# Causal attention in twelve slots per group of heads, with two probability buffers and a mask added by matmuls

### What is the reference?

```python
x = x + _L1_attn_ref(_layernorm(x, axis=-1), ...)

kqv = x @ W_kqv + b_kqv
k, q, v = jnp.split(kqv, 3, axis=-1)          # each (b, s, 16, 16)
attn = jnp.einsum('bqhd,bkhd->bhqk', q, k) * (1.0 / jnp.sqrt(jnp.float32(D)))
bias = slopes[:, None, None] * jnp.tril(rel)  # rel = j - i
bias = jnp.where(j > i, NEG_INF, bias)
attn = jax.nn.softmax(attn + bias[None], axis=-1)
y = jnp.einsum('bhqk,bkhd->bqhd', attn, v).reshape(b, s, e)
return y @ W_proj + b_proj
```

### What does the change do?

TensorE, ScalarE and VectorE go through each group in twelve slots, one unit of scores by key in each. The twelve units by query of the next group are put into the first eight slots, its maxima are turned in slot 9, and the outputs of the group before, the projections and the head turns get slots of their own. The probabilities have two buffers. The high and low parts have one buffer for both halves, and some constants share memory with later tiles. The mask rows and the GpSimd selects go; after each score by key, a matmul of the identity with a 128x128 tile of 0 and -1e30 adds the mask to the diagonal tile. DVE's normalising is done one group later.

```diff
+    SCORES_AT = (1, 2, 1, 2, 1, 2, 1, 2, 0, 0, 0, 0)
+    TURN_AT, OUTPUTS_AT, KEPT_AT, TURN_OUTPUTS_AT = 9, 3, 7, 11
...
-        prob = sb("prob", [P, GH, HEAD_COLS])
+        prob = sb("prob", [P, 2, GH, HEAD_COLS])
...
-        hi, lo = sb("hi", [P, 2, KT, S], F32R), sb("lo", [P, 2, KT, S], F32R)
+        hi, lo = sb("hi", [P, 2, S], F32R), sb("lo", [P, 2, S], F32R)
...
             def score_by_key(b, gr, u):
...
                 for t, off in K_UNITS[u % 3]:
-                    last = pe.matmul(st_ps[:, u % 2, off:off + S - t * P], ks[:, head, t * P:(t + 1) * P], qs[:, head, t * P:],
-                                     start=True, stop=True)
+                    pe.matmul(st_ps[:, u % 2, off:off + S - t * P], ks[0:ROWS, head, t * P:(t + 1) * P], qs[0:ROWS, head, t * P:],
+                              start=True, stop=False)
+                    last = pe.matmul(st_ps[:, u % 2, off:off + P], ident_r[:, :], causalT[:, :], start=False, stop=True)
...
             def outputs(b, gr, t):
...
-                    pe.wait_ge(masked, GH * (n + 1))
+                    pe.wait_ge(exp_done, UNITS * (n + 1))
...
             def body(b, nxt, _):
...
+                    scored = 0
                     for u in range(UNITS):
+                        for _ in range(SCORES_AT[u] if following[0] is not None else 0):
+                            score_by_query(*following, scored)
+                            scored += 1
+                        if u == TURN_AT and following[0] is not None:
+                            turn_maxima(*following)
+                        if OUTPUTS_AT <= u < OUTPUTS_AT + TB and (gr or not first):
+                            outputs(*before, u - OUTPUTS_AT)
+                        if gr == 0 and u in (0, 1, 8, 10):
+                            project_v(b, (0, 1, 8, 10).index(u))
+                        if gr == 1 and nxt is not None:
+                            if u == 0:
+                                norm.tensor(nxt, free=[(v_kept, 2 * b + 2)])
+                            if u in (2, 8):
+                                project_qk(nxt, (2, 8).index(u))
+                        if gr == 2 and not first:
+                            if u == 0:
+                                turn_heads(b - 1, nxt)
+                            if u in (2, 7, 8, 10):
+                                project_out(b - 1, (2, 7, 8, 10).index(u))
+                        if gr == 3 and nxt is not None and u in (0, 8):
+                            project_qk(nxt, 2 + (0, 8).index(u))
+                        if u == TURN_OUTPUTS_AT and (gr or not first):
+                            turn_outputs(*before)
                         score_by_key(b, gr, u)
-                        if u + AHEAD < UNITS:
-                            ahead(u + AHEAD)
...
# GpSimd
-            def mask(b, gr):
...
-                for h in range(GH):
-                    wait_apart(pool, exp_done, UNITS * n + 3 * h + 3, (ready, READY))
-                    below(prob[:, h, 0:2 * BANK].rearrange("p (u q) -> p u q", u=2)[:, :, 0:P])
-                    below(prob[:, h, 2 * BANK - P:2 * BANK + P].rearrange("p (u q) -> p u q", u=2)).then_inc(masked, 1)
...
# ScalarE
-            def exponentials(b, gr):
+            def exponential(b, gr, u):
...
-                after(act, o_done, n)
...
+                if u == 0:
+                    after(act, o_done, n - 1)
...
# VectorE
+                    maxima_ahead(0, 1, 2)
+                    if gr >= 2 or not first:
+                        normalise(*two_before)
+                    maxima_ahead(3, 4)
...
+                    maxima_ahead(*range(5, UNITS))
...
+                    if ahead[0] is not None:
+                        low_maxima(*ahead)
```

More of the change, by code:

```diff
@@ L1672, in spread_half, with place_maxima @@
                     for dst, src in ((qs, (hi, lo)[part % 2][:, 0]), (ks, (hi, lo)[part // 2][:, 1])):
-                        sp.dma_start(dst[rows, heads, :].bitcast(F32), src[:, half, :].bitcast(F32)).then_inc(spread[half], 16)
+                        sp.dma_start(dst[rows, heads, :].bitcast(F32), src.bitcast(F32)).then_inc(spread[half], 16)
+            def place_maxima(b, gr):
+                sp.wait_ge(m_low, b * G + gr + 1)
+                for i, part in enumerate((m_hi, m_lo)):
+                    sp.dma_start(qs[ROW_M + i:ROW_M + i + 1, gr * GH:(gr + 1) * GH, :].rearrange("o h (t q) -> o (h t) q", t=TB).bitcast(F32),
+                                 part[:, gr % 2, :].bitcast(F32)).then_inc(m_placed[gr], 16)
             spread_half(0, 0)
+            spread_half(0, 1)
+            place_maxima(0, 0)
             def body(b, nxt, _):
+                first = isinstance(b, int) and b == 0
                 for gr in range(G):
[L1680 to L1685, removed]
+                    if gr == 0 and not first:
+                        sp.wait_ge(exp_done, UNITS * G * b)
                         spread_half(b, 1)
                     if gr == 2 and nxt is not None:
+                        sp.wait_ge(exp_done, UNITS * (G * b + 2))
                         spread_half(nxt, 0)
+                    if gr < G - 1:
+                        place_maxima(b, gr + 1)
+                    elif nxt is not None:
+                        place_maxima(nxt, 0)
             over_sequences_ahead(sp, body)
@@ L1722, in _ @@
[L1722 to L1727, removed]
+            pool.wait_ge(ready, 4)
@@ L1740, in _ @@
             pool.memset(causal[:, :], 0.0).then_inc(ready, 1)
-            pool.wait_ge(ready, READY - 2)
+            pool.memset(causalT_f[:, :], 0.0).then_inc(ready, 1)
+            pool.wait_ge(ready, READY - 3)
+            pool.affine_select(out=causalT_f[:, :], in_=causalT_f[:, :], compare_op=ALU.is_ge, fill=NEG, base=0,
+                               pattern=[[1, P]], channel_multiplier=-1).then_inc(ready, 1)
             pool.memset(v[:, :, :, HD:HD + 1], 1.0).then_inc(ready, 1)
@@ L1748, in _ @@
                 gather(1, t)
+            norm.gpsimd(1)
             pool.wait_ge(x_done, 2)
             def body(b, nxt, following):
[L1753 to L1769, removed]
+                for gr in range(G):
+                    if gr == 0 and following is not None:
+                        stage(following)
+                        gather(following, 0)
+                    if gr == 1 and following is not None:
+                        gather(following, 2)
+                    if gr == 2:
+                        pool.wait_ge(norm.rows_done, b * TB + TB)
+                        xb = g.x[:, bass.ds(b * TB, TB), :]
+                        pool.tensor_tensor(xb, xb, b_out[:, :].unsqueeze(1).broadcast_to([P, TB, D]), ALU.add).then_inc(x_biased, 1)
+                    if gr < 2 and following is not None:
+                        gather(following, 2 * gr + 1)
+                    if gr == 3 and following is not None:
+                        norm.gpsimd(following)
             over_sequences_ahead(pool, body)
@@ L1776, in project_qk @@
                     pe.wait_ge(norm.columns_done, b + 1)
-                if i >= 2:
-                    pe.wait_ge(qk_lo, 4 * b + i - 1)
+                if isinstance(b, int) and b == 0 and i >= 2:
+                    pe.wait_ge(qk_lo, i - 1)
+                elif i >= 2:
+                    pe.wait_ge(x_done, 2 * b + i - 3)
                 for k in range(KT):
@@ L1783, in project_v @@
             def project_v(b, t):
-                if t == 0:
-                    pe.wait_ge(qk_lo, 4 * b + 4)
-                    after(pe, x_done, 2 * b)
+                if t % 2 == 0:
+                    pe.wait_ge(qk_lo, 4 * b + 3 + t // 2)
                 for k in range(KT):
@@ L1806, in turn_maxima @@
                 pe.wait_ge(max_done, UNITS * (n + 1))
-                after(pe, o_normed, n - 1)
+                after(pe, o_normed, n - 2)
                 pe.transpose(m_ps[0:GH * TB, 0:P], most[:, gr % 2].rearrange("p h t -> p (h t)"), g.ident[:, :]).then_inc(m_turned, 1)
@@ L1836, in turn_outputs @@
                 pe.wait_ge(o_kept, n + 1)
-                after(pe, m_low, min(n + 2, B * G) if isinstance(n, int) else n + 2)
+                pe.wait_ge(m_low, min(n + 3, B * G) if isinstance(n, int) else n + 3)
                 after(pe, o_normed, n)
@@ L1880, in body @@
                     following = (b, gr + 1) if gr < G - 1 else (nxt, 0)
[L1882 to L1912, removed]
-                        output(2, 3)
-                        ahead(3)
-                        if nxt is not None:
-                            project_qk(nxt, 0)
-                        ahead(4)
-                        if nxt is not None:
-                            project_qk(nxt, 1)
@@ L1964, in high_qk @@
                 act.wait_ge(qk_done, 4 * b + i + 1)
-                if i % 2 == 0:
-                    after(act, spread[i // 2], SPREAD * b)
-                act.activation(hi[:, i % 2, i // 2, :], work[:, i % 2, :], ACT.Identity,
```

(103 more changed lines are left out.)

113 lines of the change are left out of this document (43 added, 70 removed).

### What does the profiler show before the change?

The page is one execution under the profiler, slowest core; times in us unless marked ns, Lnnn a source line. Parts: engine busy times, 40 slices in busy tenths (PEclk is TensorE's granted clock), DMA queues, the critical chain, the costliest instruction groups (busy, mean ns, idle before and its releaser), DMA issues. The chain is left out here.

```text
span 2802.4 us, 36128 instructions
## 1 busy us (share of the span) xinstructions
PE 2360.9 (84%) x10514; PEld 1651.6 (59%) x10515; DVE 1208.9 (43%) x3389; ACT 681.6 (24%) x1269; POOL 551.1 (20%) x748
## 2 busy tenths in 40 slices
PE   5887677650799957898899987989899999999998
PEld 3554344350577734555555555777677777777776
DVE  3442788661233345656665543544322222222234
ACT  1221233310111122444444441211122222222211
POOL 1110333227000032333333220010620000000043
PEclk9997899855899977878887778987999999999999
DMA  6000000032122213333332210005311011011033
GB/s 212 0 0 19 0 1 0 31 144 104 58 65 64 64 58 80 77 77 76 72 76 59 49 32 19 4 32 182 142 53 34 30 34 34 30 34 34 25 91 94
DMA packets 122391, 160.27 MB, mean 57 GB/s; under 512 B 21106, under 2 KB 90546, under 8 KB 122034
## 3 DMA queue, kind: packets, MB, share of 16 engines
q1 hardware_dynamic: 110002, 125.53, 15.9%
q0 software_dynamic: 12288, 33.57, 3.8%
HBM read 75.68 MB, written 49.28 MB: 45 GB/s over the span
## 5 line engine op out<-in xcount | busy, mean ns | idle before, releaser
L1437 PE MATMUL e_up_ps<-e_wgu,e_xT 128*128 x1152 | 344.9, 452 | 0.0
L2051 DVE CUSTOM_DVE_ANT_0 a_s_ps<-a_s_ps,a_causal 128x512 f32<-128x512 f32 (+3 forms) x512 | 242.5, 512 | 227.7 <-PE a_s_ps L1800 209.8
L1543 DVE TENSOR_TENSOR e_h<-e_act_g,e_up_ps 128x344 f32<-128x344 f32 x208 | 106.6, 512 | 490.6 <-PE e_ht_ps L1444 405.6
L1437 PEld LDWEIGHTS e_up_ps<-e_wgu,e_xT 128*128 128x128 f32 x1152 | 218.9, 190 | 103.7
L1470 ACT ACTIVATE e_act_g<-e_up_ps 128x344 f32<-128x344 f32 x208 | 95.2, 458 | 695.5 <-DVE e_h L1543 381.0
L1800 PE MATMUL a_s_ps<-a_ks,a_qs 68*128 68x512 f32 (+3 forms) x512 | 202.4, 445 | 48.0 <-DVE a_most L2051 35.4
L1982 ACT ACTIVATE a_prob<-a_st_ps 128x512 f32<-128x512 f32 (+1 forms) x384 | 189.4, 525 | 109.9 <-PE a_st_ps L1817 108.6
L1817 PE MATMUL a_st_ps<-a_qs,a_ks 128*128 128x512 f32 (+3 forms) x512 | 180.7, 422 | 22.1 <-ACT a_prob L1982 19.8
L1453 PE MATMUL e_y_ps<-e_wd,e_hT 128*128 x864 | 198.4, 379 | 0.0
L1392 POOL DMA_INDIRECT e_wgu<-slots_y,slot x64 | 61.1, 955 | 662.0 <-DMA slots_y<-e_y 608.5
L1800 PEld LDWEIGHTS a_s_ps<-a_ks,a_qs 68*128 68x128 f32 x512 | 108.2, 228 | 126.7 <-DVE a_most L2051 70.2
(11 more groups left out here) (384 smaller groups left out, 3819.6 us busy)
## 6 DMA issues: line engine op xcount, KB each, us to landing
e_xin<-slots_x SPq DMA_DIRECT2D x144, 128.0 KB, 2.0
slots_y<-e_y SPq DMA_DIRECT2D x144, 128.0 KB, 1.7
slots_x<-zero_row SPq DMA_DIRECT2D x1, 9216.0 KB, 27.0
e_w<-in_L_ffn_w SPq DMA_DIRECT2D x16, 512.0 KB, 9.8
a_qs<-a_hi SPq DMA_DIRECT2D x32, 256.0 KB, 4.9
a_ks<-a_hi SPq DMA_DIRECT2D x32, 256.0 KB, 4.6
a_qs<-a_lo SPq DMA_DIRECT2D x32, 256.0 KB, 6.2
a_ks<-a_lo SPq DMA_DIRECT2D x32, 256.0 KB, 7.3
```

The costliest lines, as they stand in the source:

```text
L1437: last = pe.matmul(up_ps[:, 2 * half_ + u_, 0:H], xT[:, j, k * P:(k + 1) * P], up[:, k, u_, half_ * H:(half_ + 1) * H], start=k == 0, stop ...
L1543: dve.tensor_tensor(h[:, half_ * H:(half_ + 1) * H], act_g[:, :], up_ps[:, 2 * half_ + 1, 0:H], ALU.mult).then_inc(h_kept, 1)
L2051: last = dve.tensor_tensor_reduce(s_ps[:, u % 2, off:off + cols], s_ps[:, u % 2, off:off + cols], causal[:, S - cols:], 1.0, -3.0e38, ALU. ...
```

### How long did it take before?

| what | before |
|---|---|
| time, median of 3 | 2802.5 us |
| profiled execution: time, span | 2804.12 us, 2802.4 us |
| mean granted TensorE clock | 0.884 |
| matmuls of the scores by key (L1817), first to last start | 1089.5 to 1675.5 us, x512 |
| scores by query (L1800) | 1072.1 to 1657.7 us, x512 |
| whole span, PE / DVE / ACT / POOL busy | 2360.9 / 1208.9 / 681.6 / 551.1 us |

### What was predicted before the run?

A loop of VectorE's work, the maxima's turn, issues and a landing was taken to bound each group: 14 to 15 us, 16 with stalls, against 18.3. Over 32 groups 74 us saved, so 2730 us, range 2665 to 2800.

### What happened to the run time?

Slower: a run takes 3.9% more time than it did.

The kernel after takes 2905.2 us (median of ten runs, 2898.9 to 2925.2) against 2799.2 us before: a ratio of 1.0393, interval [1.0366, 1.0421]. It is 3.9% slower, about 110 us. The profiled execution took 2932.76 us, more than any of these ten, so differences of its trace (2931.0 - 2802.4 = 128.6 us) are somewhat larger than those of the medians.

The account below looks back on a forecast made before the run.

Parts of the forecast that it names:

- Step 1: New group of heads: loop of VectorE's own work 11.3 us, maxima turn 1 us, issues and landing 1.9 us; 16 us with stalls.
- Step 2: This stage: no engine is the plain limit; TensorE's 90% busy time is largely matmul latency, and the order costs.
- Step 3: Old group of 19.2 us: first score by key starts 9.4 us in, and all twelve crowd into the last 8 us.
- Step 4: Mask matmuls in the new groups: 16 a group come onto the path, 0.13 us each, 2.1 us of TensorE.
- Step 5: Outside the group estimate: no term for the hardware loop's turn; nothing added for the shorter set-up or the end.
- The strongest other way that the prediction named: TensorE nearly full at clock 0.83: 512 masks add 67 us, spreading wins nothing, 2870 us; slower had chance 0.16.

### Why was the prediction wrong?

The prediction said 2730 us, with 2665 to 2800 us as range; the kernel takes 2905 us. It judged that spreading TensorE's work over twelve slots would shorten a group of heads from 18.3 to 16 us. A group takes 22.3 us on average (714.7 / 32).

**The main cause.** In the new order TensorE's own pace is on the path of every slot, the change adds 512 matmuls there, and for about half of the stage TensorE runs at 1.2 GHz. Of the 128.7 us by which the stage grew, 105.0 are busy time of TensorE. By undoing one part at a time: without the 512 mask matmuls the kernel took 2845 us, 71 us less, and with the stage's hardware loop written out 2868 us, 43 us less. Together these would be about the whole loss of 110 us, but they were not taken away in one kernel, and such gains need not add: moving a DMA burst away from the loop's turn gave 15 us alone and nothing once the masks were out. With that burst moved and the masks out, the new order was still 1.3% slower than the old one.

What the clock has in it can be estimated from the traces, as it can't be set. The stage has about 370 us at 1.2 GHz (2 x 0.26 x 714.7) and had about 235 us (2 x 0.20 x 586.0). In the new order a us at the lower level costs 0.44 us, so up to 160 us. In the old order about 70 us of it lay where a us costs 0.49 us (9.44 us at a clock of 0.95 against 10.77 us at 0.83 for the same 64 matmuls) and 155 us where it costs 0.12 us (11.30 us at 0.80 against 11.76 us at 0.64 for the same 35), so about 55 us. The first price has a second pair behind it (24.1 us at a clock of 0.65 gives 0.43 us); the other two rest on one pair of stretches each.

**Step 1, the group of 16 us.** The loop of VectorE's maxima, their turn and their placement was estimated at 14 to 15 us, 16 us with stalls. Groups at full clock take 16.3 to 16.9 us, but that the number fits is luck, for this loop is not what bounds them. TensorE is busy for 15.8 of the 16.9 us and VectorE for 11.4; without the masks such a group took 15.7 us, and with each mask added twice 18.2 us, with the same work on VectorE. (The 62% busy time of VectorE that the sum used is also that of one stretch; over the stage it is 58%.) The prediction took the mean clock of the stage as given, and it is what changed: 0.80 before, 0.74 after. The same kind of group, with the same 98 matmuls, took 16.9 us at a clock of 1.00 and 22.9 us at 0.70. At 0.70, 0.60 x 22.9 = 13.7 us are at the lower level, and they cost 6.0 us, 0.44 us each.

**Step 2, "TensorE is not the limit, only the order costs".** This was the step that failed. TensorE's 90% busy time was put down to the latency of matmuls, and no term of the sum has TensorE in it. In the new order it is the limit: a group grows with its matmuls and with its share at 1.2 GHz, as above. Before, the clock was lower in the second part of each group (0.75 against 0.86 in the first part, over 30 groups), where TensorE had fewer matmuls and waited for VectorE and ScalarE, and there a slow TensorE costs a quarter as much. The new order has no such part: any slot at 1.2 GHz is longer.

**Step 3, where the old order lost its time.** The prediction blamed the crowding of the scores by key. With the 512 mask matmuls added to the old order and nothing else changed, the kernel took 2763 us, 42 us less than before, with the clock of the stage up from 0.80 to 0.96 (groups of 15.6 to 18.3 us in one of the middle sequences). So much of what the slots were to win was a low clock in the old order, and the masks alone, in the old order, won it.

**Step 4, the price of the masks.** The prediction said that 2.1 us of them a group, 0.13 us each, come to lie on the path, but its sum of 14 to 16 us has no such term. Leaving them out of the new order gave 71 us, 0.14 us each. That the size fits is luck as well. The 0.13 us were read from eight float32 matmuls whose starts are 0.11 us apart (1.04 us counts the length of the last, too). At full clock 16 more masks made a group longer by 1.2 us, so 0.07 to 0.08 us each, 38 us in all; the rest of the 71 us seems to have come with the clock, 0.74 with the masks and 0.78 without. The strongest other way that the prediction named, 2870 us with the masks adding their full time and the spreading winning nothing, was the nearer one, and slower got 16 chances in 100.

**Step 5, what was left out.** The turn of the hardware loop. In the new schedule the spread of 2.1 MB is issued on it, with the gathers behind. VectorE stood for 5.3 and 5.5 us and TensorE for 6.5 and 3.1 us, and the first group of a sequence took 34 us. In the same trace it took 24.8 us where the same spread and gathers met no turn of the loop, and with the loop written out 23 to 26 us. With the burst moved and the loop kept, the first stall fell to 3.1 us, but the group still took 28.7 us, with TensorE at 1.2 GHz for most of it (a clock of 0.62).

**What stays open.** Why the clock stays down so long in the slots, and why the same group has it at 1.00 in one sequence and at 0.70 in the next. More matmuls there raised it in part (the masks twice: 0.76 to 0.82, at a cost of 6 us instead of 60), but not in the first two groups of a middle sequence, and with the scores by key issued twice the kernel only got slower, to 2950 us. With the loop written out, a first group still ran at 0.61 with no stall in it. Other parts of the change were not undone one by one: the single buffer of the high and low parts, the later normalising, the second probability buffer and the mask rows that went.

### What carries over to other kernels?

Before an order of work is judged by its busy times, read the granted clock per phase, and ask which engine the phase waits for: a low clock is cheap where TensorE waits anyway and dear where it sets the pace, so evening out a schedule can turn a cheap low clock into a dear one. When a sum has a term for work that comes to lie on the path, check that the term is in it. Price the new order at both levels of the clock, not at the mean of the old one. Keep large DMA bursts off the turn of a hardware loop (a first group took 34 us with both, 24.8 us with the burst and no turn, 28.7 us with the turn and the burst moved), and look at the first microseconds behind it in the timeline.

### What did the runs show of the hardware that was not expected?

- Adding 512 matmuls made a kernel faster by 1.5%: 128-column matmuls in the waits of the old order took the clock of the stage from 0.80 to 0.96.
- TensorE stayed at the lower clock for 16.2 us in a row while the profile called it busy for 16.00 of them (65 matmuls). A busy share of nearly one, by the profile, does not mean that the clock will rise; the ends of matmuls are modelled there.
- At a loop's turn with 2.1 MB of spread and 1 MB of gathers in the queues, VectorE stood for 5.3 and 5.5 us in "issue" waits, with instruction packets of 8 KB starting in between; with the spread starting 12.5 us behind the placement of the maxima instead of 1.6 us, it was 3.1 and 0.6 us. With the same burst and no jump back (the first pass of the loop), the longest such wait was 0.7 us.
- The same lower clock has two prices: 0.44 us for each us at 1.2 GHz in groups where TensorE is idle for 1.1 us of 17 to 23, and about 0.12 us where it waits for 2.3 us of 11.3.
